# Feed-forward passes: the first expert's weight moved from its activations to the output tile

**Profiler page.** The page is one execution under the profiler, slowest core; times in us unless marked ns, Lnnn a source line. Parts: engine busy times, 40 slices in busy tenths (PEclk is TensorE's granted clock), DMA queues, the critical chain, the costliest instruction groups (busy, mean ns, idle before and its releaser), DMA issues.

```text
span 954.4 us, 13646 instructions
## 1 busy us (share of the span) xinstructions
PE 784.6 (82%) x3956; PEld 478.8 (50%) x3956; DVE 575.9 (60%) x1723; ACT 420.5 (44%) x1216; POOL 431.3 (45%) x1212
## 2 busy tenths in 40 slices
PE   0858787749996969798788988979889999796998
PEld 0435544535473723256554575546554455474546
DVE  1545463643332214988887948988989769933233
ACT  0422242313311106655747636777478778411320
POOL 1122202330400055876575668888557658830030
PEclk9978786968997869889967955565678878798899
DMA  9000000000000000000000000000000000000000
GB/s 330 8 1 0 1 1 1 0 1 0 1 1 0 3 0 1 1 2 2 1 3 1 4 1 2 2 2 2 1 2 2 1 2 2 2 12 12 1 0 23
DMA packets 7114, 10.36 MB, mean 11 GB/s; under 512 B 1216, under 2 KB 5952, under 8 KB 7008
## 3 DMA queue, kind: packets, MB, share of 16 engines
q1 hardware_dynamic: 7008, 9.23, 2.9%
HBM read 8.13 MB, written 1.05 MB: 10 GB/s over the span
## 4 chain that ended last, share of the span: by engine, by line
PE 42%; DVE 18%; POOL 6%; issue 6%; ACT 6%; DVEq 1%; ACTq 0%; POOLq 0%
PE ps L808 6%; PE ps L776 5%; PE ps L785 4%; PE ps L793 4%; DVE a_below L2055 3%; DVE a_below L2062 3%; PE ps L1503 3%; PE ps L1312 3%; PE ps L1523 3%; DVE a_m L2060 3%; ACT a_junk L1684 2%; PE ps L1447 2%; DVE a_y L2017 2%; DVE a_m L2064 2%; DVE a_mb L2110 2%
## 5 line engine op out<-in xcount | busy, mean ns | idle before, releaser
L1684 ACT ACTIVATE a_junk<-a_y,a_thr 128x260 bf16<-128x260 f32 (+3 forms) x256 | 141.0, 558 | 18.8 <-POOL a_thr L1809 18.8
L1706 ACT ACTIVATE a_prT<-ps 128x256 f32<-128x256 f32 (+3 forms) x128 | 48.5, 430 | 55.7 <-PE ps L1508 55.6
L785 PE MATMUL ps<-f_tm,b1l 128*128 128x512 f32 x128 | 67.9, 642 | 1.9 <-ACT f_aT L846 1.6
L2055 DVE SCALAR_TENSOR_TENSOR a_below<-a_y,a_thr 128x260 f32<-128x260 f32 (+3 forms) x128 | 66.9, 563 | 0.8 <-DVE xn L2123 0.8
L776 PE MATMUL ps<-xnT,w 128*128 128x512 f32 x128 | 66.7, 652 | 0.6 <-ACT f_aT L846 0.6
L2017 DVE TENSOR_SCALAR_CACHE_REDUCE a_y<-ps,a_little 128x260 f32<-128x260 f32 (+3 forms) x64 | 33.1, 547 | 54.5 <-PE ps L1450 39.4
L859 POOL TENSOR_TENSOR f_aT<-f_aT,f_wT 128x512 f32<-128x512 f32 x24 | 31.4, 1324 | 65.5 <-ACT f_aT L846 65.4
L2062 DVE MATCH_REPLACE8 a_below<-a_m,a_below 128x260 f32<-128x260 f32 (+3 forms) x128 | 60.3, 477 | 0.0
L846 ACT ACTIVATE f_aT<-ps,cols 128x512 f32<-128x512 f32 x48 | 31.6, 688 | 65.0 <-PE ps L785 64.9
L2060 DVE MAX8 a_m<-a_below 128x8 f32<-128x260 f32 (+3 forms) x128 | 56.7, 483 | 0.0
L2064 DVE MAX8 a_m<-a_below 128x8 f32<-128x260 f32 (+3 forms) x128 | 56.5, 481 | 0.0
(11 more groups left out here) (346 smaller groups left out, 1889.2 us busy)
## 6 DMA issues: line engine op xcount, KB each, us to landing
w2a<-in_w2a SPq DMA_DIRECT2D x1, 1536.0 KB, 13.8
w_in<-in_w_in SPq DMA_DIRECT2D x1, 1288.0 KB, 8.9
x<-in_x SPq DMA_DIRECT2D x1, 1024.0 KB, 5.1
w<-in_w SPq DMA_DIRECT2D x1, 1024.0 KB, 11.4
out<-x SPq DMA_DIRECT2D x8, 128.0 KB, 1.8
w_out<-in_w_out SPq DMA_DIRECT2D x1, 512.0 KB, 9.9
b1l<-in_b1l SPq DMA_DIRECT2D x1, 512.0 KB, 12.1
wq<-in_wq SPq DMA_DIRECT2D x1, 512.0 KB, 9.1
```

What stands on the lines that cost most here:

```text
L785: pe.matmul(self.hidden_bank(r, f), T.b1l[:, f * P:(f + 1) * P], self.tm[:, s, :], start=False, stop=True, skip_group_check=True).then_inc ...
L1684: act.activation(junk[:, u % 2, 0:width(g)], y[:, g % YR, u, 0:width(g)], ACT.Sign, bias=bias(u), scale=-1.0, accum_out=out[:, g % 2, u:u ...
L2055: dve.scalar_tensor_tensor(z, yu, thr2[:, q, u:u + 1], yu, ALU.is_lt, ALU.mult).then_inc(s_low, 1)
```

**Starting point.**

| what | value |
|---|---|
| time, median of 3 runs | 958.6 us (952.59 to 959.11) |
| profiled execution: its time, its span | 956.17 us, 954.4 us |
| granted TensorE clock, mean of the span | 0.819 |
| busy: PE, DVE, POOL, ACT | 784.6, 575.9, 431.3, 420.5 us |
| chain that ended last: PE, DVE, POOL, ACT, issue | 42%, 18%, 6%, 6%, 6% |
| 205 to 292 us (pass 0, front of pass 1): PE, DVE, ACT busy | 76.04, 33.72, 20.92 of 87 us |
| 336 to 470 us (pass 1 in attention): PE, DVE, POOL busy | 113.36, 89.74, 88.83 of 134 us |
| 700 to 870 us (pass 2 in attention): PE, DVE, POOL busy | 149.86, 128.23, 106.30 of 170 us |
| 870 to 954 us (pass 3): PE, DVE, ACT busy | 74.21, 27.57, 16.40 of 84 us |

**Reference program.**

```python
probs = softmax(x @ Wr + br)
w, idx = top_k(probs, 2)                       # two weights of each token, not renormalised
combine = einsum('tk,tke->te', w, one_hot(idx, 8))
base_h1 = x @ W1 + b1
t1 = einsum('td,erd->ter', x, A1)
l1 = einsum('ter,efr->tef', t1, B1) * 2.0
a = gelu_new(base_h1[:, None, :] + l1)
ca = a * combine[:, :, None]
mix = ca.sum(axis=1)
t2 = einsum('tef,erf->ter', ca, A2)
l2 = einsum('ter,edr->td', t2, B2) * 2.0
out = mix @ W2 + combine.sum(-1, keepdims=True) * b2 + l2
x = x + out
```

**Modification.** The output is divided by the first weight and multiplied by it at the end. The first expert's activations are not scaled at all. The second's are scaled by the ratio of the two weights, which is `ex[:, t, 1]`, the exponential of the second logit's distance from the first; only this one row is turned by TensorE (four products for each pass instead of eight) and copied by ScalarE. VectorE's eight `dve_scale` products of each pass go. `w` now holds the first weight (1 / sum of exponentials) and `wsum` the sum of both, each in two buffers by the parity of the pass. `dve_out` multiplies the output tile in PSUM by the first weight and adds x, as one three-operand instruction in place of an addition.

```diff
--- before.py
+++ after.py
@@ -665,7 +665,7 @@
         self.s_tm = sem("tm")
         self.s_h = (sem("h0"), sem("h1"))
         self.s_g = (sem("g0"), sem("g1"))
-        self.s_sc = (sem("sc0"), sem("sc1"))
+        self.s_sc = sem("sc")
         self.s_rk = (sem("rk0"), sem("rk1"))
         self.s_mix = sem("mix")
         self.s_t2 = sem("t2")
@@ -686,8 +686,8 @@
         self.gap = sb("gap", [P, TPB, NE])
         self.ex = sb("ex", [P, TPB, NE])
         self.esum = sb("esum", [P, TPB])
-        self.w = sb("w", [P, TPB, 2])
-        self.wsum = sb("wsum", [P, TPB])
+        self.w = sb("w", [P, 2, TPB])
+        self.wsum = sb("wsum", [P, 2, TPB])
         self.t1 = sb("t1", [P, SEQ])
         self.tm = sb("tm", [P, 2, SEQ])
         self.t2 = self.tm
@@ -752,12 +752,11 @@
 
     def pe_weights(self, pe, r):
         T = self.T
-        pe.wait_ge(self.s_w, r + 1)
+        pe.wait_ge(self.s_ex, r + 1)
         pe.wait_ge(self.s_ix, r + 1)
-        for s in range(2):
-            for t in range(TPB):
-                last = pe.matmul(T.ps[:, self.bank(r, "weights")[s], t * P:(t + 1) * P],
-                                 self.w[:, t, s:s + 1].to_broadcast([P, P]), T.ident[:, :], start=True, stop=True)
+        for t in range(TPB):
+            last = pe.matmul(T.ps[:, self.bank(r, "weights")[0], t * P:(t + 1) * P],
+                             self.ex[:, t, 1:2].to_broadcast([P, P]), T.ident[:, :], start=True, stop=True)
         last.then_inc(self.s_wTp, 1)
 
     def hidden_bank(self, r, f):
@@ -789,7 +788,8 @@
         T, bank = self.T, self.bank(r, "ranks")[s]
         pe.wait_ge(self.s_g[1], (r + 1) * FT)
         for f in part:
-            pe.wait_ge(self.s_sc[s], r * FT + f + 1)
+            if s:
+                pe.wait_ge(self.s_sc, r * FT + f + 1)
             last = pe.matmul(T.ps[:, bank, :], T.w2a[:, f, DM:DM + P], self.act(r, s, f), start=(f == 0),
                              stop=(f == FT - 1))
         if f == FT - 1:
@@ -822,6 +822,9 @@
 
     def act_softmax(self, act, r):
         act.wait_ge(self.s_gap, r + 1)
+        if r:
+            act.wait_ge(self.s_w, r)
+            act.wait_ge(self.s_wTp, r)
         act.activation(self.ex[:, :, :], self.gap[:, :, :], ACT.Exp).then_inc(self.s_ex, 1)
 
     def act_index(self, act, r):
@@ -835,9 +838,8 @@
         own = self.bank(r, "weights")
         act.wait_ge(self.s_wTp, r + 1)
         if r:
-            act.wait_ge(self.s_sc[0], r * FT)
-            act.wait_ge(self.s_sc[1], r * FT)
-        act.activation(self.wT[:, :, :], self.T.ps[:, own[0]:own[0] + 2, :], ACT.Copy).then_inc(self.s_wT, 1)
+            act.wait_ge(self.s_sc, r * FT)
+        act.activation(self.wT[:, 0, :], self.T.ps[:, own[0], :], ACT.Copy).then_inc(self.s_wT, 1)
 
     def act_gelu(self, act, r, f, s):
         act.wait_ge(self.s_h[s], r * FT + f + 1)
@@ -856,7 +858,7 @@
         if f == 0:
             pool.wait_ge(self.s_wT, r + 1)
         pool.wait_ge(self.s_g[1], r * FT + f + 1)
-        pool.tensor_tensor(self.act(r, 1, f), self.act(r, 1, f), self.wT[:, 1, :], ALU.mult).then_inc(self.s_sc[1], 1)
+        pool.tensor_tensor(self.act(r, 1, f), self.act(r, 1, f), self.wT[:, 0, :], ALU.mult).then_inc(self.s_sc, 1)
 
     def link(self, dve, ins):
 
@@ -903,12 +905,12 @@
 
     def dve_weights(self, dve, r):
         dve.wait_ge(self.s_ex, r + 1)
+        if r >= 2:
+            dve.wait_ge(self.s_x, (r - 1) * TPB)
         self.link(dve, dve.tensor_reduce(self.esum[:, :], self.ex[:, :, :], AX_X, ALU.add))
-        self.link(dve, dve.reciprocal(self.esum[:, :], self.esum[:, :]))
-        dve.tensor_tensor(self.w[:, :, :], self.ex[:, :, 0:2], self.esum[:, :].unsqueeze(2).to_broadcast([P, TPB, 2]),
-                          ALU.mult).then_inc(self.s_w, 1)
-        dve.wait_ge(self.s_w, r + 1)
-        self.link(dve, dve.tensor_tensor(self.wsum[:, :], self.w[:, :, 0], self.w[:, :, 1], ALU.add))
+        self.link(dve, dve.reciprocal(self.w[:, r % 2, :], self.esum[:, :]))
+        dve.scalar_tensor_tensor(self.wsum[:, r % 2, :], self.ex[:, :, 1], 1.0, self.w[:, r % 2, :], ALU.add,
+                                 ALU.mult).then_inc(self.s_w, 1)
 
     def own_expert(self, dve, out, values, r, s):
         return dve.scalar_tensor_tensor(out, self.idxT[:, s, :], self.T.cols[:, C_E:C_E + 1], values, ALU.is_equal,
@@ -923,22 +925,17 @@
         self.link(dve, self.own_expert(dve, self.tm[:, 1, :], self.t1[:, :], r, 1))
         dve.tensor_tensor(self.tm[:, 1, :], self.tm[:, 1, :], self.tm[:, 0, :], ALU.subtract).then_inc(self.s_tm, 1)
 
-    def dve_scale(self, dve, r, f):
-        if f == 0:
-            dve.wait_ge(self.s_wT, r + 1)
-        dve.wait_ge(self.s_g[0], r * FT + f + 1)
-        dve.tensor_tensor(self.act(r, 0, f), self.act(r, 0, f), self.wT[:, 0, :], ALU.mult).then_inc(self.s_sc[0], 1)
-
     def dve_bias(self, dve, r):
         T = self.T
+        dve.wait_ge(self.s_w, r + 1)
         for t in range(TPB):
-            dve.scalar_tensor_tensor(self.x_tile(r, t), T.rows[:, R_B2:R_B2 + DM], self.wsum[:, t:t + 1],
+            dve.scalar_tensor_tensor(self.x_tile(r, t), T.rows[:, R_B2:R_B2 + DM], self.wsum[:, r % 2, t:t + 1],
                                      self.x_tile(r, t), ALU.mult, ALU.add).then_inc(self.s_xa, 1)
 
     def dve_mix(self, dve, r, part=range(FT)):
         dve.wait_ge(self.s_rk[0], r + 1)
         for f in part:
-            dve.wait_ge(self.s_sc[1], r * FT + f + 1)
+            dve.wait_ge(self.s_sc, r * FT + f + 1)
             dve.tensor_tensor(self.act(r, 0, f), self.act(r, 0, f), self.act(r, 1, f), ALU.add).then_inc(self.s_mix, 1)
 
     def dve_ranks(self, dve, r):
@@ -952,8 +949,8 @@
     def dve_out(self, dve, r, t):
         dve.wait_ge(self.s_xa, (r + 1) * TPB)
         dve.wait_ge(self.s_dn, r * TPB + t + 1)
-        dve.tensor_tensor(self.x_tile(r, t), self.T.ps[:, self.bank(r, "down")[t % 2], 0:DM], self.x_tile(r, t),
-                          ALU.add).then_inc(self.s_x, 1)
+        dve.scalar_tensor_tensor(self.x_tile(r, t), self.T.ps[:, self.bank(r, "down")[t % 2], 0:DM],
+                                 self.w[:, r % 2, t:t + 1], self.x_tile(r, t), ALU.mult, ALU.add).then_inc(self.s_x, 1)
 
 
 WIDE = dict(turn=(0, 1), logits=(2, 3), index=(0, 1), weights=(2, 3), hidden=(4, 5, 6, 7), ranks=(4, 5), down=(0, 1))
@@ -1065,8 +1062,6 @@
     if n == 2:
         F.dve_weights(dve, r)
         F.dve_masked(dve, r)
-    elif FRONT <= n < FRONT + FT:
-        F.dve_scale(dve, r, n - FRONT)
     elif n == FRONT + FT:
         F.dve_bias(dve, r)
     elif n in (14, 15):
@@ -2140,11 +2135,8 @@
             F.dve_weights(dve, 0)
             F.dve_masked(dve, 0)
             F.dve_norm(dve, 1)
-            for f in range(FT):
-                F.dve_scale(dve, 0, f)
-                if f == 3:
-                    F.dve_normed(dve, 1)
-                    F.dve_bias(dve, 0)
+            F.dve_normed(dve, 1)
+            F.dve_bias(dve, 0)
             F.dve_mix(dve, 0)
             F.dve_ranks(dve, 0)
             F.dve_route(dve, 1)
@@ -2201,8 +2193,6 @@
             F.dve_route(dve, 3)
             F.dve_weights(dve, 3)
             F.dve_masked(dve, 3)
-            for f in range(FT):
-                F.dve_scale(dve, 3, f)
             F.dve_bias(dve, 3)
             F.dve_mix(dve, 3)
             F.dve_ranks(dve, 3)
```

**Effect.** The edit cost 0.91% of the run time.

The changed kernel took 963.24 us (median of 7 runs, 961.94 to 966.85), the kernel before 953.17 us beside it (median of 7, 949.99 to 959.11): a ratio of 1.0091, 95% interval 1.0059 to 1.0123. The forecast was 7 us faster; by the medians it came out 10 us slower. The span of the profiled execution is 961.5 us (954.4 before), its mean granted clock 0.817 (0.819 before).

The account below looks back on a forecast made before the run. A chain of waits changing between TensorE, ScalarE, GpSimd and VectorE, TensorE leading in the lone passes, was taken as the bound; 2.8 + 0.9 + 1.5 + 3 + 0.5 - 1.6 = 7.1 us, from 958.6 to 951.5 us, range 942 to 958.

Parts of the forecast that it names:

- no stage gets a new shape: Whole kernel: GpSimd still scales the second expert and TensorE's products are the same, so every stage keeps its shape.
- The strongest way to be slower: Attention steps: freed VectorE time meets other waits, granted clock falls longer; 1.2% gives 970 us; slower at all 0.07.
- Halved weights in the passes that run alone: First and last pass: weight products and ScalarE's copy halve, to about 1.4 us; saves 1.4 us each, 2.8 together.
- the second pass's weights: Second pass, between two output products: turned weights cost 1.78 us, of which 0.9 goes.
- a dearer last output instruction: Ends of first and last pass: one output addition each on the path, 0.26 us dearer with its scalar.
- The second pass, woven into attention: VectorE's dropped products there: chain goes by GpSimd's product, which stays; nothing to 1 us saved, 0.5 counted.
- The third pass: Woven into attention: 1.5 us from weights and 3 from VectorE, less 1.0 for output instructions; 3.5 us saved.
- The dearer output instruction: Output addition gains a scalar: 682 ns against 422, 0.26 us each; 1.6 us added over all passes.

**Why the prediction was wrong.**

**The main cause.** The changed kernel is 0.9% slower because its numbers round differently: they make attention's top-64 estimate fail in one head, and VectorE then runs a full search of that head. From the load of the flag that asks for it to the next norm it is 1.70 us before and 15.17 us after, 13.5 us more on the chain of work that ends last. With that branch closed the changed kernel took 953.03 us instead of 963.24; the kernel before with the search forced for the same head rose from 955.89 to 966.47 us; and the changed kernel with its instructions untouched and only a constant of the first pass's norm moved from 1e-5 to 1.1e-5, the one other rounding that was tried, ran no search and took 952.9 us. The medians move by 10.2 to 10.6 us with the search, some 3 us less than the chain does at that place; where these 3 us go, no run shows.

**The step that failed** is the sentence "no stage gets a new shape", by which nothing outside the edited instructions was to cost time. It was argued from instructions that are the same in both kernels. But the program has a branch on data, and a change that scales after a sum instead of before it gives other last digits to everything behind it. The branch is in the source and none of its instructions was in the trace, so it had a price of zero in the sum; its price is 13.5 us on the chain, nearly twice the whole forecast gain of 7.1 us. The strongest way to be slower that was named, a lower granted clock, is not what happened: the mean clock was 0.819 before and 0.817 after. Which row of the head fails, and by how much it misses, no run shows. That the changed kernel without its search comes to 953 us, close to the forecast 951.5, is luck: the forecast was reckoned from 958.6 us, the median of the first three executions of the kernel before, which over seven is 953.17, and the gain was about 3 us and not 7.

**Halved weights in the passes that run alone: right.** Two traces have the old code (the kernel before, and the same with the search forced) and three the new (the changed kernel, with its branch closed, and with the other rounding). Half the weight products and half the copy were to save 1.4 us in a pass alone and 0.9 us where the second pass's weights stand between two output products, less 0.26 us for a dearer last output instruction. For pass 0 with the front of pass 1 that is 2.0 us; the stage went from 86.46 and 86.05 us in the old traces to 83.95, 84.35 and 84.39 us in the new, 2.0 on average. For the last pass it is 1.1 us; measured 77.33 and 77.38 to 76.3. The halved copy takes 0.60 us and not the 0.50 forecast, but the chain of pass 0 no longer goes by it.

**The second pass, woven into attention: mis-sized, 0.5 us forecast, about 5 measured.** From attention's first thresholds to this pass's first output product it went from 96.92 and 96.43 us to 91.6 to 91.9 us. The prediction saw GpSimd on the chain there and took VectorE to be slack, from 89.74 busy us of 134. In a shorter stretch, in which three of the pass's eight products by the first weight run, the kernel before has this (us, then busy time of each engine, granted clock, DMA share, GB/s):

```profile
core 0: us, PE busy (x) PEld busy (x) DVE busy (x) ACT busy (x) POOL busy (x), PEclk, DMA share, GB/s
379.00:409.00 30.00, 23.14 (x82) 9.38 (x82) 28.96 (x85) 21.11 (x69) 25.24 (x72) 0.89 0.00 1
```

VectorE is busy for 28.96 of 30.00 us, so it is not slack there. Yet the chain shows the gain on other engines. About 1.8 us are won up to the start of GpSimd's last two products, which in the old traces is 64.87 and 64.53 us behind the thresholds and in the new 62.68 to 63.02. Some 0.6 of them are TensorE's first four records of L776 (L775 after), 2.82 and 2.49 us in the old traces and 1.85 to 2.19 in the new. Most of the rest is won in GpSimd's own pieces of the chain: its first two products there, for one, take 2.79 us in the old traces and 2.49 in the new. The other 3.1 us follow those last two products (32.05 and 31.90 us to the first output product, then 28.9). The chains of the old code go there through half of the second expert's low-rank products on TensorE; this is the kernel before, then the same with the search forced:

```profile
412.28 5.96 PE ps L793 x8
```

```profile
407.43 5.80 PE ps L793 x8
```

The mean granted clock in these pieces is 0.61 and 0.63. The same eight records take 3.70 us in each new trace, at a granted clock of 1.00, and the chain goes by GpSimd there. So a good part of the gain is TensorE's clock; whether the freed VectorE brings the higher clock about was not tried.

**The third pass, 1.5 + 3 - 1.0 = 3.5 us forecast: not seen.** The sum counted halved weight products (1.5), two of VectorE's products taken off the chain and the rest of its load (3), and four dearer output instructions (1.0). From its weights to its first output product the old code took 124.42 and 124.22 us, the new 123.79, 127.65 and 120.90, 124.1 on average; the mean granted clock was 0.84 and 0.84, then 0.82, 0.80 and 0.85. The weights went from 3.05 to 1.81 us, 1.2 of the 1.5 forecast. The two products on the chain there, 2.35 us, went, but the instructions that make the masks behind them took 2.95 us of the chain in the changed kernel where they had taken 1.85. In front of it, two of the three new traces are 3.7 us longer. The time of the same matrix product (L740) shows why; first the stretch that it takes, 3.63 us, in the changed kernel with the branch closed, then in the kernel before (columns as above, ending in granted clock, DMA share, GB/s):

```profile
688.79:692.42 3.63, 3.63 (x6) 1.09 (x6) 1.48 (x15) 0.00 (x0) 0.82 (x4) 0.50 0.00 0
```

```profile
695.69:697.52 1.83, 1.83 (x6) 0.59 (x6) 1.49 (x15) 0.00 (x0) 1.42 (x6) 1.00 0.00 0
```

3.63 us at a granted clock of 0.50 (1.2 GHz) against 1.83 us at 1.00 (2.4 GHz), with TensorE busy throughout in both. With the products just before it (L736, 3.51 us against 1.88) this is 3.4 of the 3.7 us. In the third new trace, the one with the search, L740 takes 1.83 us too, with the same instructions. What lowers the clock at that moment was not tried, so whether the change brings this about stays open, and with it why some 8 us won in the other passes (2.0, 4.9 and 1.1) leave about 3 us of time when no search runs: 953.03 and 952.9 us against 955.89. Even these 3 us are not clear of noise, as the kernel before took 953.17 us in another set of executions.

**The dearer output instruction: mis-sized.** The output instruction that also multiplies by the first weight was charged 0.26 us more than the plain addition, 682 less 422 ns. The 682 ns was the mean of a group of another three-operand instruction, the bias, in which some had been held up, up to 1489 ns; its median was 480. In the last pass of the kernel before, four of these ran beside three GpSimd products and took 4.69 us together. In place, the new form has a median of 484 ns against 424, so 0.06 us each, and the last instruction of the kernel shows 0.48 against 0.42.

**What to carry to other kernels.**

Look for branches on data in the source before pricing a change, also those the trace never took: any change of arithmetic order ahead of one can switch it on or off, and its body's price belongs beside the sum as a risk. When a kernel is slower by far more than its edited instructions can cost, compare the two traces by stages first and look for instructions that one has and the other has not; and separate rounding from instructions by perturbing one constant. When a stage gains more than its edited instructions were priced at, compare the same records on the chains of both traces, with the granted clock beside them; a busy share does not say where the time goes. Take durations as medians where a group's longest member is far above its mean.

**What the runs showed of the hardware.**

VectorE's products of the first expert's tiles and GpSimd's of the second's held each other up in the kernel before. On its timeline (start us, us), VectorE's and then GpSimd's multiplications of pass 2:

```profile
753.20 2.35 DVE L930 TENSOR_TENSOR a_big<-a_big,f_wT 128x512 f32<-128x512 f32 x2
791.43 2.35 DVE L930 TENSOR_TENSOR a_big<-a_big,f_wT 128x512 f32<-128x512 f32 x2
```

```profile
751.99 3.02 POOL L859 TENSOR_TENSOR a_big<-a_big,f_wT 128x512 f32<-128x512 f32 x2
...
791.45 1.79 POOL L859 TENSOR_TENSOR xnT<-xnT,f_wT 128x512 f32<-128x512 f32 x1
```

Two VectorE products that take 0.69 us each elsewhere took 2.35 us together, and GpSimd's took 1.79 us, or 3.02 us for two, against a usual 1.27 each. With VectorE's products gone, GpSimd's longest fell from 1928 to 1295 ns. The Trainium skill, "SBUF — State Buffer", section "Who interferes with whom", says that a VectorE instruction with two SBUF inputs contends with a GpSimd instruction that reads SBUF, since the second input comes through a read interface they share; these traces agree, 1.06 us for the late VectorE product (1753 less 693 ns).

TensorE's granted clock differed between executions of equal code: from pass 2's first output product to pass 3's norm the kernel before took 41.15 us at a mean granted clock of 0.92, and with the forced search, the same instructions in that stage, 44.72 us at 0.81, with TensorE busy for 36.12 and 39.71 us.
